# Gather buffers fourteen in place of twelve, one-hot tiles twelve in place of sixteen, in a graph layer

### Which function is being tuned?

```python
xn = _layernorm(x, axis=-1)
# gnn: segment_sum(edge_weight[:, None] * xn[src], dst, 6250)
x = x + _L0_gnn_ref(xn, edge_weight, src, dst) + _L0_mix_ref(xn[None], ...)[0]
x = x + _L0_ffn_ref(_layernorm(x, axis=-1)[None], ...)[0]
```

```python
kv_mod = jnp.einsum('bhni,bhnj,bhne->bhije', kn, kn, vN)
kv = jnp.einsum('bhnd,bhne->bhde', kn, vN)
y = A * jnp.einsum('bhni,bhnj,bhije->bhne', qn, qn, kv_mod) + scale ** 2 * Bc * jnp.einsum('bhnd,bhde->bhne', qn, kv) + scale ** 4 * Cc * vsum
```

### What does the change do?

The ring of gathered rows has fourteen buffers and the ring of one-hots twelve tiles. The waits that guard the reuse of each follow the sizes. The ring of gathered rows now begins under the last 128 columns of the buffers in which the sorted records arrive; the buffer there is made the fourteenth, and its first gather waits until all records are unpacked. In the tail, the units from the third on share a semaphore two by two, so the third unit waits for the loads of the third and fourth.

```diff
--- before.py
+++ after.py
@@ -29,7 +29,9 @@
 NT = 50
 NP = NT * P
 EB = 8
-GB = 12
+GB = 14
+WB = 12
+assert WB % 4 == 0
 NBK = 49
 CT = 16
 NCH = 49
@@ -268,9 +270,10 @@
         used[0] = over
         oT0 = [part([P, 512]) for _ in range(2)]
         late0 = used[0]
-        wdA = part([P, 2 * EB, P])
-        wd = [wdA[:, k, :] for k in range(2 * EB)]
+        wdA = part([P, WB, P])
+        wd = [wdA[:, k, :] for k in range(WB)]
         gx = [part([P, C]) for k in range(GB)]
+        gx = gx[1:] + gx[:1]
         ROW0 = 2 * X * 1024 - NK * C
         assert used[0] <= ROW0, used[0]
         rows = big[:, ROW0:].rearrange("p (t c) -> p t c", t=NK)
@@ -553,7 +556,7 @@
         f_meta = sem("f_meta")
         s_ysc = sems("s_ysc", 4)
         s_xb = sem("s_xb")
-        s_zl = sems("s_zl", NU)
+        s_zl = sems("s_zl", 2 + (NU - 2) // 2)
         s_cst = sem("s_cst")
         s_crt = sem("s_crt")
         s_csc = sem("s_csc")
@@ -572,6 +575,10 @@
             ADDS.append(ADDS[-1] + sums(what, i))
 
         block = ctx.enter_context(nc.Block())
+
+        def load_group(u):
+
+            return u if u < 2 else 1 + u // 2
 
         def unit_rows(table, u, n):
 
@@ -685,7 +692,7 @@
             for u in range(NU):
                 n = unit_tiles(u)
                 for k, a in ((0, zc[u]), (1, z1[u])):
-                    sp.dma_start(a[:, 0:n, :], unit_rows(sum_dram[k], u, n)).then_inc(s_zl[u], 16)
+                    sp.dma_start(a[:, 0:n, :], unit_rows(sum_dram[k], u, n)).then_inc(s_zl[load_group(u)], 16)
                 if u == 0:
                     sp.dma_start(gamma_b, gamma.partition_broadcast(P)).then_inc(s_gb, 16)
             for u in range(NU):
@@ -794,6 +801,8 @@
             for t in range(2 * EP):
                 if t % 64 == 0:
                     pool.wait_ge(s_recs, t // 64 + 1)
+                if t == GB - 1:
+                    pool.wait_ge(s_recs, NRB)
                 if t >= GB and t % 2 == 0:
                     pool.wait_ge(s_pair, ORDER["edge", (t - GB) // 2] + 1)
                 pool.indirect_dma_start(out=gx[t % GB], out_offset=None, in_=xn_dram,
@@ -931,11 +940,11 @@
             def offsets(q):
 
                 if 4 * q < 2 * EP:
-                    if 4 * q >= 2 * EB:
-                        act.wait_ge(s_pair, ORDER["edge", 2 * q - EB + 1] + 1)
+                    if 4 * q >= WB:
+                        act.wait_ge(s_pair, ORDER["edge", 2 * q - WB // 2 + 1] + 1)
                     act.wait_ge(s_recs, NRB)
                     for t in range(4 * q, 4 * q + 4):
-                        act.activation(wd[t % (2 * EB)], iotaP, ACT.Square, scale=-1.0, bias=locA[:, t:t + 1]).then_inc(s_off, 1)
+                        act.activation(wd[t % WB], iotaP, ACT.Square, scale=-1.0, bias=locA[:, t:t + 1]).then_inc(s_off, 1)
 
             def evac_xT(s, k):
                 act.wait_ge(s_xTp, s + 1)
@@ -1395,7 +1404,7 @@
             def weights(q):
 
                 if 4 * q < 2 * EP:
-                    mine = wdA[:, 4 * q % (2 * EB):4 * q % (2 * EB) + 4, :]
+                    mine = wdA[:, 4 * q % WB:4 * q % WB + 4, :]
                     v.wait_ge(s_off, 4 * (q + 1))
                     v.scalar_tensor_tensor(out=mine, in0=mine, scalar=0.0,
                                            in1=wA[:, 4 * q:4 * q + 4].unsqueeze(2).broadcast_to([P, 4, P]),
@@ -1645,7 +1654,7 @@
             def combine_front(u):
 
                 n = unit_tiles(u)
-                v.wait_ge(s_zl[u], 32)
+                v.wait_ge(s_zl[load_group(u)], 32 if u < 2 else 64)
                 link(v.tensor_tensor(zc[u][:, 0:n, :], zc[u][:, 0:n, :], z1[u][:, 0:n, :], ALU.add))
                 row_stats(lambda j: zc[u][:, j, :], u, n)
                 v.sem_inc(s_cst, 1)
@@ -1874,9 +1883,9 @@
                     if j == 0:
                         pe.wait_ge(s_gath[e % (GB // 2)], 32 * (e // (GB // 2) + 1))
                     if e < PAIRED:
-                        a = pe.matmul(ps_pair[p % 2][:, 0:C], wd[t % (2 * EB)], gx[t % GB], start=(j == 0), stop=(j == 1))
+                        a = pe.matmul(ps_pair[p % 2][:, 0:C], wd[t % WB], gx[t % GB], start=(j == 0), stop=(j == 1))
                     else:
-                        a = pe.matmul(ps_pair[p % 2][:, C * j:C * (j + 1)], wd[t % (2 * EB)], gx[t % GB], start=True, stop=True)
+                        a = pe.matmul(ps_pair[p % 2][:, C * j:C * (j + 1)], wd[t % WB], gx[t % GB], start=True, stop=True)
                 a.then_inc(s_pair, 1)
 
             def proj(i):
```

### What does the profiler show before the change?

One profiled execution on the slowest core, in us unless ns is written; L12 is line 12 of the kernel. 1 busy time (PEld: TensorE's weight loads), 2 busy tenths in 40 slices (PEclk: granted clock), 3 DMA queues, 4 the chain that ended last, 5 costly groups with the idle time before them and its releaser, 6 DMA issues.

```text
span 2244.6 us, 43435 instructions
## 1 busy us (share of the span) xinstructions
PE 1870.0 (83%) x12039; PEld 1269.1 (57%) x12040; DVE 1507.3 (67%) x3764; ACT 1100.2 (49%) x3168; POOL 1335.8 (60%) x1255
## 2 busy tenths in 40 slices
PE   4677876888888888799999999997765999999930
PEld 3454553455555555545555555555764888999930
DVE  6989898888888888755555555665654444433357
ACT  3765652344433434355665655663642444455533
POOL 1233435777777777777777777772774666444433
PEclk8788887899999999999999999998557999999975
DMA  9410111333333333233333333366764555555574
GB/s 321 135 56 24 29 28 38 91 93 90 94 92 92 92 92 92 87 104 112 117 113 110 110 108 106 118 104 104 240 214 118 99 99 100 100 105 104 104 238 149
DMA packets 150087, 248.22 MB, mean 111 GB/s; under 512 B 25312, under 2 KB 109410, under 8 KB 149922
## 3 DMA queue, kind: packets, MB, share of 16 engines
q0 software_dynamic: 64496, 144.32, 27.1%
q1 hardware_dynamic: 82466, 99.36, 14.5%
q10 hardware_dynamic: 2960, 2.57, 0.4%
HBM read 182.25 MB, written 63.91 MB: 110 GB/s over the span
## 4 chain that ended last, share of the span: by engine, by line
PE 37%; DVE 5%; DMA 4%; issue 4%; POOL 4%; ACT 2%; DVEq 1%; SPq 1%; POOLq 0%; ACTq 0%
PE bqk L2158 7%; PE b L1877 6%; PE bank L2138 5%; PE bank L2014 4%; PE bqk L2025 4%; POOL z_dram L808 3%; DMA mid<-z_dram 2%; PE b L1892 2%; PE b L1879 2%; PE b L2128 1%; PE b L1890 1%; POOL big L799 1%; DVE big L1657 1%; PE bqk L2033 1%; PE bqk L2053 1%
## 5 line engine op out<-in xcount | busy, mean ns | idle before, releaser
L799 POOL DMA_INDIRECT big<-xn_dram,big x832 | 847.3, 1018 | 299.8 <-issue 225.8
L1877 PE MATMUL b<-big 128*128 128x256 f32 x1468 | 391.0, 392 | 10.8 <-DVE acc L1413 4.5
L1877 PEld LDWEIGHTS b<-big 128*128 128x128 f32 x1468 | 259.3, 190 | 169.8 <-DVE acc L1413 81.4
L1413 DVE TENSOR_TENSOR acc<-acc,b 128x256 f32 x465 | 193.1, 415 | 195.5 <-PE b L1877 159.3
L828 POOL DMA_INDIRECT sum_dram<-mid,idxy x113 | 175.4, 1552 | 228.4 <-DMA sum_dram<-mid,idxy 115.7
L938 ACT ACTIVATE big<-big 128x128 f32<-128x128 f32 x832 | 265.6, 403 | 33.9 <-DVE big L1389 18.7
L2138 PEld LDWEIGHTS bank<-late,mid 128*128 128x128 f32 x1808 | 220.0, 193 | 8.4 <-issue 3.0
L2138 PE MATMUL bank<-late,mid 128*128 128x128 f32 x1808 | 222.9, 277 | 0.0
L2158 PE MATMUL bqk<-big,mid 128*128 x896 | 215.4, 383 | 0.0
L1002 ACT ACTIVATE big<-bank 128x512 f32<-128x512 f32 (+1 forms) x208 | 102.3, 579 | 163.0 <-PE bank L2014 163.0
L1751 DVE TENSOR_TENSOR mid<-bqk,mid 128x256 f32<-128x256 f32 x112 | 47.5, 424 | 191.9 <-PE bqk L2158 191.9
(11 more groups left out here) (344 smaller groups left out, 3523.6 us busy)
## 6 DMA issues: line engine op xcount, KB each, us to landing
big<-w SPq DMA_DIRECT2D x32, 512.0 KB
mid<-z_dram SPq DMA_DIRECT2D x114, 130.0 KB, 2.2
mid<-b SPq DMA_DIRECT2D x113, 128.0 KB, 3.4
big<-xn_dram,big POOLq DMA_INDIRECT x832
sum_dram<-mid SPq DMA_DIRECT2D x19, 640.0 KB, 11.9
big<-sum_dram SPq DMA_DIRECT2D x18, 640.0 KB, 13.2
acc<-x_pad SPq DMA_DIRECT2D x10, 640.0 KB, 5.8
xn_dram<-big SPq DMA_DIRECT2D x9, 640.0 KB, 3.3
```

The costliest lines, as they stand in the source:

```text
L799: pool.indirect_dma_start(out=gx[t % GB], out_offset=None, in_=xn_dram, in_offset=bass.IndirectOffsetOnAxis(ap=dstA[:, t:t + 1], axis=0)). ...
L1413: v.tensor_tensor(mine, mine, ps_pair[p % 2][:, C * j:C * (j + 1)], ALU.add).then_inc(s_add, 1)
L1877: a = pe.matmul(ps_pair[p % 2][:, 0:C], wd[t % (2 * EB)], gx[t % GB], start=(j == 0), stop=(j == 1))
```

### How long did it take before?

| | before |
|---|---|
| time, median of 3 | 2245.22 us |
| profiled execution | 2246.67 us |
| span of the profile | 2244.6 us |
| TensorE matmul busy | 1870.0 us (83%) |
| VectorE busy | 1507.3 us (67%) |
| ScalarE busy | 1100.2 us (49%) |
| GpSimd busy | 1335.8 us (60%) |
| TensorE busy in 1100 to 1200 us | 99.54 of 100 us |
| VectorE / ScalarE / GpSimd busy there | 56.08 / 59.75 / 74.80 us |

### What was predicted before the run?

The prediction took TensorE to bound the query stage and VectorE to pace the key stage. Twelve pairs at 3.7 us cost 44 us, gather buffers return 3: 2245 + 44 - 3 = 2286 us, range 2264 to 2300.

### What happened to the run time?

New time over old: 1.0119, so slower.

The changed kernel takes 2271.97 us (2269.82 to 2272.43, six runs), beside 2244.94 us before: 1.0119 times as long, with a 95% interval of 1.0106 to 1.0132. That is 27 us slower. The forecast was 2286 us, in a range of 2264 to 2300.

The account below looks back on a forecast made before the run.

Parts of the forecast that it names:

- the even half: Query stage: fifth offsets, held for an edge product, start about 1.3 us later; squares and last answer follow, losing 1.3 us.
- the odd half: Query stage: first offsets wait for the half's first edge product, delaying four squares and the second select; TensorE loses about 2.4 us.
- the gathers: Query stage: two more gather buffers remove the edge product's waits for gathered rows, giving back about 3 us.
- the key turns: Key stage: VectorE sets the pace and ScalarE idles 5.46 us, so offsets 3 to 4 us later fit; no cost.
- 0 to 2 us on the tail: Tail: pairing the loads may delay one unit, costing 0 to 2 us.

### Why the forecast had the right cause and too large a loss

**The cause.** The main cause of the 27 us is the shorter ring of one-hots together with the place of two groups of offsets in ScalarE's order. With twelve tiles in place of sixteen, the guard of a tile's reuse looks for an edge product one group later. Twice in each pair of query halves that product had not run when ScalarE came to the offsets, and ScalarE stood still with the squares behind it that TensorE needed next. TensorE waited 19.0 us in twelve selects and 14.9 us in twelve answers that it did not wait for before; putting the offsets behind the squares at these two places, with twelve tiles kept, took the kernel from 2271.97 us (27.0 above the kernel before) to 2240.5 us (2.6 below it, each as timed together with it). With the gather buffers back at twelve and the one-hots left at twelve it took 2273.15 us, so the gather buffers have no part in the loss.

**Right: where.** The forecast named both places, the first offsets of an odd half and the fifth of an even half, and that twelve pairs of halves pay.

**Right in size: the even half.** It gave 1.3 us for the answer's wait, since the held offsets start later and the squares stand behind them; the trace has 1.25 us, and moving these offsets alone gave back 14.7 us of the whole. From the start of the edge product, the answer begins 4.44 us later in place of 3.27, so it moved by 1.17 us.

**Too large: the odd half.** The forecast took 2.4 us for the select's wait; the trace has 1.58. The step that failed is that the second select "already waits for these squares (0.76 us at 1176.26)". The row it read (`[0.76 <-ACT big L1002]`) is the select's weight load (PEld), and its idle time is that of the weight loads. The products have rows of their own, and in them the select shows no idle time. These are the rows of the kernel before:

```profile
1173.47 2.00 PE L1877 MATMUL b<-big 128*128 128x256 f32 x8
1173.56 2.06 ACT L1002 ACTIVATE big<-bank 128x512 f32<-128x512 f32 x4 [1.05 <-PE bank L2014]
...
1175.31 1.02 PE L2053 MATMUL bqk<-big 128*128 128x512 f32 x2
...
1176.26 1.14 PE L2014 MATMUL bank<-big 32*128 32x512 f32 x8
```

The product before the select kept TensorE busy until 1176.33. The squares had ended at 1175.62 and the select began at 1176.26, so there were 0.64 us of slack. After the change, in the same pair of halves, the squares end at 1186.71 and the select begins at 1186.77, so 0.06 us are left, and 0.58 us of the squares' delay had cost nothing. Counted from the start of the edge product, the squares end 4.38 us after it in place of 2.15, a delay of 2.23 us (the offsets start 0.11 us before VectorE's pickup, where the forecast put them), and 2.23 - 0.58 = 1.65 us is what the select moved. Twelve times (2.4 - 1.65) us is 9 us of the 14 us by which the forecast was too high. The even half's 0.48 us was read from a weight load as well; there the squares end 0.05 us before the answer both before and after, so that reading did no harm.

**Near in size, and a term left out: the gathers.** The forecast gave the two buffers 3 us, for the waits for rows that they take away. An interval here runs from one copy of queries by ScalarE to the next, 25 in all. The first is 18.46 us with fourteen buffers and 20.81 with twelve, the one-hots at twelve in both, so the buffers gave 2.3 us. Over all intervals more came back: TensorE's two new waits sum to 33.9 us and the stage grew by 28.1, which leaves 5.8 us. Of these, 2.41 us lie in the first interval, 1.64 in the second, 0.74 in the last but one and 0.92 in the last. In the last three of these four, TensorE had waited 1.40, 0.41 and 0.88 us for rows before the change. With twelve gather buffers these three are as long as with fourteen, so these waits went without the buffers. The likely reason is the slower pace itself, which gives the gathers time; the forecast had no term for that.

**Right: nothing elsewhere.** The forecast put nothing on the key turns and 0 to 2 us on the tail. In the key turns the offsets do start later, 4.35 us nearer to the copy where the forecast said 3 to 4, and fit. ScalarE in the changed kernel, at the start of a key turn, where before the change it stood idle for 5.46 us ahead of the copy:

```profile
759.05 1.28 ACT L947 ACTIVATE big<-big 128x128 f32<-128x128 f32 x4 [4.20 <-PE b L1886]
761.42 0.38 ACT L960 ACTIVATE big<-bqk 128x256 f32<-128x256 f32 x1 [1.09 <-DVE big L1460]
```

1.09 us of slack are left ahead of the copy. ScalarE's waits for edge products before its offsets sum to 190.4 us in the 46 key turns. That is half of what it now idles there in the whole kernel (383.5 us), and it costs nothing. The loads shared two by two in the tail show on VectorE as one more wait, 12.6 us in three in place of 11.6 us in two, and the stretch from the last turn to the end is 0.1 us longer:

```profile
DVE big L1658 <- DMA big<-sum_dram: 12.6, 3, 11.3
```

### What carries over to other kernels?

A ring's size is also a rule about order: when a ring shrinks, write down for each producer which event it now waits for, and look at what stands behind it in the same engine's queue. Work done ahead of need belongs behind work that another engine is about to wait for; here that order made a ring of twelve do as well as one of sixteen (2240.5 us beside 2243.12, with fourteen gather buffers); whether it would also help the ring of sixteen was not run. The page "Perfetto Trace Analysis" of the Trainium skill (Optimization Strategy) says that a gap which repeats can mean too few buffers; the trace agrees as to the repeat (1.58 and 1.25 us in each of twelve pairs), and the runs add that such a gap can be closed without a buffer.

Before adding buffers to a gather, see whether the gathering engine waits for a free buffer or issues without pause: in the second case more buffers may only move the wait, as the first two intervals here suggest (18.46 and 25.11 us in place of 20.87 and 22.92, in the kernel with the new order). And take the slack of a product from the matmul row, not from its weight load.

### What did the runs show of the hardware that was not expected?

GpSimd's gathers of 128 rows of 1 KB come at best one in 1.25 us (0.95 us and 0.30 us to the next), and that is so with twelve and with fourteen buffers. A query half holds eighteen of them, at least 22.5 us, while an odd half takes 21.3 us and an even one 26.7 us, so in an odd half the gathers fall behind and in an even half they can catch up. TensorE's few waits for rows, 4.5 us in the whole stage before the change, suggest that the ring evens this out at either size; no run with a much shorter ring tests it.

A short wait can cost more than itself. With both groups of offsets behind the squares, TensorE had been busy without a break from 970 to 985 us, then waited 0.25 and 1.65 us for rows with 1.1 us of work between. After that its granted clock stood near the lower level (1.2 of 2.4 GHz, a mean of 0.52) for 3.4 us, and the edge product and the select in it took 1.6 us longer together than elsewhere. In the kernel before, a wait of 1.40 us at the same place left the clock at 1.00, and so did all the waits of 1.58 us in the changed kernel.
